# VectorE's output steps of a group placed ahead of the third slot's convolution

### What does this kernel compute?

```python
h = x * rsqrt(mean(x * x) + EPS) * norm_w              # x: a layer-normed sequence of 256 x 512
gate, hBC, dt = split(h @ in_proj_w.T)                 # 8192, 8192 + 2048, 128 columns
hid, B, C = split(silu(causal_conv(hBC, conv_w, conv_b)))   # 4 taps; 8 groups of 1024 + 128 + 128
Y_diag = (C B^T * L) @ (hid * dt)                      # among the positions of a chunk
Y_off  = (C @ prev_states) * exp(A_cs)                 # from the positions before
y  = Y_diag + Y_off + Dp * hid
yg = y * silu(gate)
y  = yg * rsqrt(mean(yg * yg, per group) + EPS) * gnorm_w
out = x + y @ out_proj_w.T
```

### What was edited?

In VectorE's `step`, the call of `outputs(c)` in slot 2 moves from behind `conv(g, i, k)` to a place in front of it. `outputs` issues three instructions of 128x512 elements: `y_old` from `ps_s`, `y_sum` from `ps_d`, and `yg`. The instructions and their waits are the same, as are those of all other engines.

```diff
                     if g == LAST:
                         keep_squares(c)
+                if i == 2 and has(c) and c < LAST:
+                    outputs(c)
                 if has(g):
                     conv(g, i, k)
...
                 if i == 2:
-                    if has(c) and c < LAST:
-                        outputs(c)
                     if has(g) and g > 0:
                         keep_hid(g, 0, DUO0)
```

### Where does the old version spend its time?

The page is one execution under the profiler, slowest core; times in us unless marked ns, Lnnn a source line. Parts: engine busy times, 40 slices in busy tenths (PEclk is TensorE's granted clock), DMA queues, the critical chain, the costliest instruction groups (busy, mean ns, idle before and its releaser), DMA issues.

```text
span 271.2 us, 5491 instructions; the slowest of 8 cores (265.6 to 271.2 us)
## 1 busy us (share of the span) xinstructions
PE 249.3 (92%) x1973; PEld 187.8 (69%) x1973; DVE 202.6 (75%) x517; ACT 134.7 (50%) x281; POOL 141.0 (52%) x139
## 2 busy tenths in 40 slices
PE   5799993599999999999999999999999999998975
PEld 5586882587868776877688768876887688643553
DVE  0749977866996699669966996698669866995542
ACT  2446747236663667356745674456445744431200
POOL 5348510976287537753784468446844684340000
PEclk9779997599999999999999999999999999999997
DMA  6999999874989487949799989597956260060000
GB/s 151 294 341 299 306 339 322 266 222 146 308 256 364 126 307 239 357 140 306 237 327 300 282 295 345 182 265 259 350 177 232 48 263 4 0 228 7 0 2 19
DMA packets 15788, 60.44 MB, mean 223 GB/s; under 512 B 2417, under 2 KB 2802, under 8 KB 13458
## 3 DMA queue, kind: packets, MB, share of 16 engines
q1 hardware_dynamic: 15088, 59.26, 67.1%
q10 hardware_dynamic: 674, 0.83, 1.1%
HBM read 59.92 MB, written 0.16 MB: 222 GB/s over the span
## 4 chain that ended last, share of the span: by engine, by line
PE 64%; DVE 18%; issue 6%; DMA 5%; ACT 3%; POOL 2%; ACTq 0%; POOLq 0%; DVEq 0%
PE ps_o L915 10%; PE ps_p L734 10%; PE ps_p L735 9%; PE ps_p L736 9%; DVE cacc L1086 8%; PE ps_t L835 5%; PE ps_s L853 4%; DMA rows<-acs_rows 3%; PE ps_d L865 3%; DVE hid L1110 2%; PE ps_p L774 2%; DMA xt<-in_x_win 2%; DVE y_sum L1151 2%; DVE hcf L1119 2%; ACT cacc L571 2%
## 5 line engine op out<-in xcount | busy, mean ns | idle before, releaser
L1086 DVE SCALAR_TENSOR_TENSOR cacc<-ps_p,small,cacc 128x255 f32<-128x255 f32 (+2 forms) x240 | 92.2, 451 | 38.4 <-ACT cacc L571 38.2
L451 POOL TENSOR_TENSOR w_lo<-hid_raw,w_hi 128x512 fp32r<-128x512 f32 x64 | 81.2, 1290 | 72.3 <-ACT w_hi L541 72.3
L734 PE MATMUL ps_p<-h_hi,w_hi 128*128 128x256 f32 x288 | 86.4, 300 | 3.4 <-POOL w_lo L451 3.3
L735 PE MATMUL ps_p<-h_hi,w_lo 128*128 128x256 f32 x288 | 82.6, 287 | 0.0
L736 PE MATMUL ps_p<-h_lo,w_hi 128*128 128x256 f32 x288 | 82.4, 286 | 0.0
L734 PEld LDWEIGHTS ps_p<-h_hi,w_hi 128*128 128x128 f32 x288 | 56.3, 196 | 5.4 <-issue 3.6
L735 PEld LDWEIGHTS ps_p<-h_hi,w_lo 128*128 128x128 f32 x288 | 56.4, 196 | 0.1
L736 PEld LDWEIGHTS ps_p<-h_lo,w_hi 128*128 128x128 f32 x288 | 56.2, 195 | 0.0
L571 ACT ACTIVATE cacc<-ps_p,small 128x256 f32<-128x256 f32 x80 | 39.2, 540 | 34.0 <-PE ps_p L736 33.5
L579 ACT ACTIVATE ps_p<-cacc 128x512 f32<-128x512 f32 (+1 forms) x40 | 22.8, 570 | 61.4 <-DVE cacc L1086 61.3
L541 ACT ACTIVATE w_hi<-hid_raw 128x512 fp32r<-128x512 f32 x64 | 36.6, 624 | 0.0
(11 more groups left out here) (186 smaller groups left out, 287.5 us busy)
## 6 DMA issues: line engine op xcount, KB each, us to landing
hid_raw<-in_w_hid SPq DMA_DIRECT2D x16, 1024.0 KB, 9.2
gate_raw<-in_w_gate SPq DMA_DIRECT2D x32, 512.0 KB, 6.2
wo_raw<-in_w_out SPq DMA_DIRECT2D x32, 512.0 KB, 6.3
bc_raw<-in_w_bc SPq DMA_DIRECT2D x8, 512.0 KB, 8.8
rows<-acs_rows SPq DMA_DIRECT2D x14, 128.0 KB, 8.0
ctx_raw<-in_ctx SPq DMA_DIRECT2D x1, 1024.0 KB, 10.4
wup<-in_w_up SPq DMA_DIRECT2D x1, 1024.0 KB, 10.4
xt<-in_x_win ACTq DMA_DIRECT2D x1, 256.0 KB, 5.5
```

The lines of the kernel that those rows point to most:

```text
L451: nc.gpsimd.tensor_tensor(w_lo[:, n % WRING, :], raw_of(n)[0], w_hi[:, n % WRING, :].bitcast(F32), ALU.subtract).then_inc(w_lo_made, 1)
L734: nc.tensor.matmul(dst, hi, h_hi[:, k, :], start=first, stop=False)
L735: nc.tensor.matmul(dst, lo, h_hi[:, k, :], start=False, stop=False)
L1086: nc.vector.scalar_tensor_tensor(out=dst, in0=seen, scalar=conv_all[:, g, c, TAPS - 1 - j:TAPS - j], in1=dst, op0=ALU.mult, op1=ALU.add).t ...
```

### How fast was the old version?

| | before |
|---|---|
| median of three runs | 272.31 us (271.43 to 273.42) |
| the profiled execution's own time | 272.97 us |
| its span on the slowest core | 271.2 us (cores 265.6 to 271.2) |
| PE busy | 249.3 us, 92% |
| DVE busy | 202.6 us, 75% |
| ACT busy | 134.7 us, 50% |
| POOL busy | 141.0 us, 52% |
| mean granted TensorE clock of that core | 0.96 |

### Faster or slower?

The edit saved 1.5% of the run time.

| | before | after |
|---|---|---|
| median of four runs | 272.47 us (271.43 to 273.42) | 269.24 us (268.09 to 269.42) |
| the profiled execution's own time | 272.97 us | 268.09 us |
| its span on the slowest core | 271.2 us | 266.4 us |
| one group, from group to group | 27.42 us four times, 27.30 us twice | 26.99 us, six times |
| PE busy | 249.3 us, 92% | 247.0 us, 93% |

The medians lie 3.2 us apart. The measured ratio after to before is 0.9854, 95% interval 0.9804 to 0.9904, which is 4.0 us, with 2.6 to 5.3 us inside the interval; the quotient of the two medians is 0.988.

The account below looks back on a forecast made before the run. TensorE was taken to bound the kernel where the change acts; its 0.22 us wait in seven groups (1.5 us) plus restarts under 0.1 us each gave 1.5 to 2 us: 272.3 - 1.7 = 270.6 us, range 269.4 to 272.1.

Parts of the forecast that it names:

- The three output steps fit into the 2.3 us that VectorE idles ahead of the third slot's convolution: VectorE, third slot: output steps take 2.29 us, the idle stretch is 2.34 us, so the convolution starts when it did.
- The silu comes about 1.9 us earlier: VectorE, third slot: silu done near 149.3 us, well ahead of the end of the gate's projection at 151.06 us.
- TensorE can give back only its own wait: 2.3 us of VectorE's time per group leave the path, but TensorE gains only 0.22 us per group; the rest becomes slack.
- That wait is 0.22 us, plus under 0.1 us of restart, in seven groups: 1.5 to 2 us: TensorE, third slot's transposes: the wait gives 1.5 us over seven groups; with the restart, 1.5 to 2 us.
- The restart: TensorE's transposes no longer start from a stopped array: under 0.1 us each, estimated from 0.66 us for four behind a wait.
- The six waits for the third slot's silu, 1.4 us together, are all that TensorE waits for: Between 64 and 232 us, TensorE was said to have no other waits than these six behind the gate's projection.
- The sum: Whole kernel: a gain of 1.5 to 2 us, taken as 272.3 - 1.7 = 270.6 us.
- The chances: Whole time: faster by over 1% 0.13, within 1% 0.83, slower by over 1% 0.04.
- The way to a slower kernel: Third slot: output steps delay the convolution, tanh stands bare, about 0.6 us more wait in seven groups, 276.5 us; held unlikely.
- The rival: Theory B of the experiments: early output steps bring the gain, as PSUM banks, squares and norm come free sooner; no chance given.

Follow-up runs that it names:

- the outputs in the old place: Kernel before, output steps still behind the convolution, first duo's scaling moved behind the third slot's silu, context rounding behind the fourth's: 273.9 us, ratio 0.9986, period 27.25 us.

### Why was the prediction right in its mechanism and short in its size?

The main cause: before the change, VectorE worked through the three output steps (2.29 us) ahead of the third slot's silu, so this silu and the next came late, and TensorE, the bottleneck, waited for both: 0.30 us in the third slot (slot 2) and, in four of the groups, 0.12 us in the fourth. With the output steps moved ahead of the third slot's convolution, both waits are gone, and a group takes 26.99 us in place of 27.42 us (27.30 us where the second wait was absent). Putting 2.13 us of useless PSUM reads into the old place, the output steps still early, brought both waits back (27.25 us); putting 1.41 us there did not (26.99 us).

- *The three output steps fit into the 2.3 us that VectorE idles ahead of the third slot's convolution.* Right. The idle time in front of the convolution fell from 2.35 to 0.23 us, and the convolution is still released by ScalarE's tap.
- *The silu comes about 1.9 us earlier.* Right: it ended 3.82 us after the start of the gate's projection, and ends 1.77 us after it now, 2.05 us earlier. The 1.8 us to spare are real, since 1.41 us of added work in that place left the period at 26.99 us.
- *TensorE can give back only its own wait.* Right, and it is why 2.3 us per group off VectorE's path brought 0.3 to 0.4 us per group and not 16 us in all.
- *That wait is 0.22 us, plus under 0.1 us of restart, in seven groups: 1.5 to 2 us.* Too small in the sum. By the starts of the instructions the stretch shrank by 0.30 us, 0.31 us by the period of the groups that have this wait alone: 2.2 us in seven groups, where the forecast took 1.7 us. The restart was read off the 0.66 us of the four transposes, which doesn't show it: they take 0.66 us after the change too, without a wait. What the starts show is 0.08 us beyond the idle time of the profile.
- *The six waits for the third slot's silu, 1.4 us together, are all that TensorE waits for.* This step failed. The fourth slot's transposes waited too, in the four groups that also round a part of the context: they started 0.05 us behind the end of their silu. The list of waits showed nothing, because idle time is counted from the modelled end of a pipelined matmul, and this gap was shorter than what the model covers. The trace of the kernel before had a sign of it: its groups are not alike, four periods are 27.42 us and the next two 27.30 us. With the rounding moved behind the fourth slot's silu and nothing else changed, the four periods fell from 27.42 to 27.30 us: 0.12 us each, 0.5 us in all.
- *The sum.* The waits account for 4 x 0.43 us, 2 x 0.31 us and 0.3 us in the last group, 2.6 us. On each of the eight cores it took 194.4 us before and 191.7 to 191.8 us after from the second group's first mark, which lies ahead of the first moved instruction, to the end of the state-space block. The forecast was 1.7 us: 0.5 us are missing with the second wait, 0.5 us with the size of the first. With both put right it would have been 272.3 - 2.6 = 269.7 us, inside the range of 269.4 to 272.1 us; the median was 269.24 us. The other 0.6 us of the 3.2 us between the medians (1.4 us by the measured ratio, 4.0 us) have no step of the forecast behind them and stay open. Ahead of that mark the order of work is the same in all eight kernels that were profiled, and the last core reached it at 55.8 to 59.7 us, at 58.4 us before and 56.9 us after, while the median core reached it at 55.9 us in both. So the start spreads by more than 0.6 us from run to run, and the interval (2.6 to 5.3 us) allows the waits alone; that the start made up the rest was not tested.
- *The chances.* Faster by over 1% was given 0.13. It came out so, by 1.2% in the medians and 1.5% in the measured ratio; the waits alone are 1.0%.
- *The way to a slower kernel, output steps that don't fit and push the convolution back.* It didn't occur: 0.23 us of idle time is left in front of the convolution.

The rival, that the output steps help by being early, fell: with the steps early and two useless products, 2.75 us together, in their old place, the period was 27.87 us, longer than before the change.

### What carries over to other kernels?

Where an engine runs in program order, put work whose operands are long ready into the idle time ahead of a step that waits, and not between that step and a result that the bottleneck wants; the gain is the bottleneck's own wait and not the time moved. Size that wait from the starts of its instructions, in the group with and without it, and ask for each of its inputs when the producer ended: a start 0.05 us behind a producer's end is a wait, also where the list of waits has no row. Test it with filler of a known length that reads PSUM, short of and past the slack.

### What did the runs show of the hardware that was not expected?

**VectorE products of two SBUF tensors and GpSimd slow each other.** In the run with two spare products, a product of two SBUF tensors took 1.36 us in the median, with GpSimd at work beside it; a step of the same size from PSUM took 0.69 us in the same place. GpSimd in the run with two products, and after the change, in the same two steps:

```profile
148.02 1.49 POOL L462 TENSOR_TENSOR dec<-rows,acs_col 128x512 f32<-128x512 f32 x1
149.47 1.49 POOL L469 TENSOR_TENSOR skip<-pair,d_all 128x512 f32<-128x512 f32 x1
```
```profile
144.84 1.05 POOL L460 TENSOR_TENSOR dec<-rows,acs_col 128x512 f32<-128x512 f32 x1
145.84 1.05 POOL L467 TENSOR_TENSOR skip<-pair,d_all 128x512 f32<-128x512 f32 x1
```

The change took one such meeting away. Before it, the last output step, which reads two SBUF tensors, took 0.79 us and GpSimd's `skip` beside it 1.49 us; after it, 0.69 and 1.05 us, and GpSimd was busy 138.1 us in place of 141.0 us. It is off the path and worth nothing here: with three useless steps from PSUM in the old place, GpSimd's two steps still took 1.04 and 1.05 us, and the period was 27.25 us. The Trainium skill, page "SBUF — State Buffer", section "Who interferes with whom", says that a VectorE instruction with two SBUF inputs contends with a GpSimd instruction that reads SBUF, and that one with at most one SBUF input, outside the two-port modes, doesn't. The two fillers agree with it, 1.36 against 0.69 us.

**A wait of 2.1 us mostly cost TensorE more than its length.** With three products in the old place, each such wait on core 0 was followed by about 3 us at a granted clock of 0.50 (the 1.2 GHz level), worth another 1.55 us in each group. It was not so after every wait: on five of the eight cores one or two groups had no such stretch, and a period of 29.2 to 29.3 us in place of 30.7 us. What decides it isn't shown. The waits of 0.2 to 0.7 us in the other kernels had no such stretch: between 60 and 220 us the granted clock was 1.00 on core 0 with two products and with the outputs in the old place, and both before and after the change on the slowest core.
